# A new order of work on all engines of a software-pipelined attention kernel: the last query chunk earlier, the packing transfers in one row

### What is the reference?

```python
lin = lambda x, W: jnp.einsum('bsd,ed->bse', x, W)
q = _heads(lin(hidden_states, Wq), HEADS)
k = _heads(lin(enc, Wk), HEADS)
v = _heads(lin(enc, Wv), HEADS)
kv = _heads(lin(vip, Wk_vip), HEADS)
vv = _heads(lin(vip, Wv_vip), HEADS)
out = _sdpa(q, k, v).transpose(0, 2, 1, 3).reshape(b, sq, d)
vip_out = _sdpa(q, kv, vv).transpose(0, 2, 1, 3).reshape(b, sq, d)
out = lin(out, Wo)
vip_out = lin(vip_out, Wo_vip)
return out + VIP_SCALE * vip_out + residual
```

### What does the change do?

The bank maps of queries and guides get a new alternation, with the semaphore waits that go with it. Query chunk 4 moves on TensorE before pair 6 and behind guide 3, with ScalarE's and VectorE's evictions of it moved too, and the spreads and the halves of the output projection move later among the guides and values. SyncE issues all six packing transfers and the maxima in one row, ahead of `bring_heads` 1, and `bring_vip` is split in two halves with a wait of their own; the residual's load goes ahead of `pack_last`. `turn_max` moves ahead of half-output 2,0. GpSimd's and ScalarE's orders follow. No arithmetic and no transfer is added or taken away.

```diff
@@ -233,8 +233,8 @@
         kvip_bank = [v_flat[1], s_flat[0]]
         value_bank = [o_bank[0][:], o_bank[1][:], s_flat[0], s_flat[1]]
-        QUERY_AT = {True: (0, 1, 0, 1, 0), False: (0, 1, 0, 0, 0)}
-        GUIDE_AT = {True: (1, 0) * 5, False: (1, 1, 0, 1, 1, 0, 1, 0, 1, 0)}
+        QUERY_AT = {True: (0, 1, 0, 1, 0), False: (0, 1, 0, 1, 0)}
+        GUIDE_AT = {True: (1, 0) * 5, False: (1, 0, 0, 1) + (1, 0) * 3}
         sel_bank = {False: [o_bank[0][:], o_bank[1][:], o_bank[0][:]], True: [q_bank[0][:], q_bank[1][:], s_flat[0]]}
         out_bank = {(t, False): [o_bank[0], o_bank[1]] for t in range(BLK)}
         out_bank |= {(0, True): [o_bank[0], o_bank[1]], (1, True): [v_flat[0], v_flat[1]]}
@@ -347,13 +347,14 @@
                 reach(sp, tail_rdy, BATCHES * j + b)
                 sp.dma_start(o_all[0:REST, FULL, :], o_raw[32:HD, :, :]).then_inc(repacked, 16)
-            def bring_vip(j, b):
-
-                reach(sp, otlo_rdy[2], BATCHES * j + b)
-                for half in range(2):
-                    place = half ^ b
-                    sp.dma_start(o_all[place * VROWS:(place + 1) * VROWS, KC, :],
-                                 o_raw[SUM_AT + 2:KEPT, half * PAIRS:(half + 1) * PAIRS, :]).then_inc(repacked, 16)
+            def bring_vip(j, b, half):
+
+                u = BATCHES * j + b
+                sp.wait_ge(kept, PAIRS * u + (half + 1) * PAIRS // 2)
+                reach(sp, otlo_rdy[2], u)
+                place = half ^ b
+                sp.dma_start(o_all[place * VROWS:(place + 1) * VROWS, KC, :],
+                             o_raw[SUM_AT + 2:KEPT, half * PAIRS:(half + 1) * PAIRS, :]).then_inc(repacked, 16)
             def load_residual(j, b):
                 u = BATCHES * j + b
@@ -375,22 +376,21 @@
                 if not last:
                     sp.wait_ge(xlo_rdy, XPARTS * (u + 2))
                     load_x(j + 1, b)
+                if has_last(j, b):
+                    load_residual(*last_unit(j, b))
                 if more:
                     pack_last(nj, nb)
-                if has_last(j, b):
-                    load_residual(*last_unit(j, b))
                 bring_heads(j, b, 0)
                 if more:
-                    pack(nj, nb, 0)
+                    for a in range(PARTS):
+                        pack(nj, nb, a)
+                    bring_max(nj, nb)
                 bring_heads(j, b, 1)
-                if more:
-                    pack(nj, nb, 1)
-                    pack(nj, nb, 2)
-                    bring_max(nj, nb)
+                bring_vip(j, b, 0)
                 bring_heads(j, b, 2)
                 bring_sums(j, b)
+                bring_vip(j, b, 1)
                 bring_heads(j, b, 3)
-                bring_vip(j, b)
                 bring_tails(j, b)
                 if has_last(j, b):
                     store(*last_unit(j, b))
@@ -473,10 +473,8 @@
                     pe.wait_ge(qlo_rdy, c - 1)
                 elif c == 2:
                     pe.wait_ge(qlo_rdy, CHUNKS * u + 1)
-                elif c == 3:
-                    pe.wait_ge(qlo_rdy, CHUNKS * u + 3)
                 else:
-                    pe.wait_ge(guide_max, JOBS * u + 3)
+                    pe.wait_ge(guide_max, JOBS * u + {3: 1, 4: 3}[c])
                 m, at, bank = SIZES[c], STARTS[c], q_bank[QUERY_AT[first][c]]
                 terms = []
                 for kk in range(FULL):
@@ -498,10 +496,10 @@
                 if first and i < 2:
                     pe.wait_ge(qlo_rdy, 4 + i)
-                elif not first and i in (0, 2, 5):
-                    pe.wait_ge(qlo_rdy, CHUNKS * u + {0: 2, 2: 4, 5: 5}[i])
-                elif not first and i in (1, 3, 4):
-                    pe.wait_ge(guide_max, JOBS * u + {1: 1, 3: 2, 4: 4}[i])
+                elif not first and i in (0, 1, 3, 5):
+                    pe.wait_ge(qlo_rdy, CHUNKS * u + {0: 2, 1: 3, 3: 4, 5: 5}[i])
+                elif not first and i in (2, 4):
+                    pe.wait_ge(guide_max, JOBS * u + i)
                 else:
                     pe.wait_ge(guide_max, JOBS * u + i - 1)
                 bank = q_bank[GUIDE_AT[first][i]]
@@ -671,40 +669,40 @@
                 if not before:
                     pe.wait_ge(kdiag1_rdy, PARTS)
                 guide(nj, nb, 0)
+                values(j, b, 1)
+                last_spread(0)
+                last_spread(1)
                 scores(j, b, 3)
-                last_spread(0)
+                guide(nj, nb, 1)
                 queries(nj, nb, 3)
-                guide(nj, nb, 1)
-                values(j, b, 1)
-                last_spread(1)
+                guide(nj, nb, 2)
                 values(j, b, 2)
-                guide(nj, nb, 2)
+                last_spread(2)
+                scores(j, b, 4)
                 guide(nj, nb, 3)
-                scores(j, b, 4)
-                last_spread(2)
                 scores(j, b, 5)
                 queries(nj, nb, 4)
+                scores(j, b, 6)
                 guide(nj, nb, 4)
-                scores(j, b, 6)
                 values(j, b, 3)
+                guide(nj, nb, 5)
+                values(j, b, 4)
+                guide(nj, nb, 6)
                 last_output(0, 0)
-                guide(nj, nb, 5)
-                guide(nj, nb, 6)
-                values(j, b, 4)
+                guide(nj, nb, 7)
+                scores(j, b, 7)
                 last_output(0, 1)
-                scores(j, b, 7)
-                guide(nj, nb, 7)
+                guide(nj, nb, 8)
+                values(j, b, 5)
                 last_output(1, 0)
-                values(j, b, 5)
-                guide(nj, nb, 8)
+                guide(nj, nb, 9)
                 last_output(1, 1)
+                turn_max(nj, nb)
+                last_output(2, 0)
                 values(j, b, 6)
-                guide(nj, nb, 9)
-                last_output(2, 0)
-                turn_max(nj, nb)
                 last_output(2, 1)
+                values(j, b, 7)
                 last_output(3, 0)
-                values(j, b, 7)
                 last_output(3, 1)
             def text_keys(c, kk):
@@ -864,23 +862,29 @@
                     if second(j, b):
                         split_wo(c)
+                def next_split(part):
+                    if not last:
+                        split_x(j + 1, b, part)
+
                 low_probs(j, b, 0)
                 second_weights(0)
                 low_probs(j, b, 1)
                 second_weights(1)
                 low_probs(j, b, 2)
                 second_weights(2)
-                last_low(0)
                 low_probs(j, b, 3)
                 second_weights(3)
+                last_low(0)
                 last_low(1)
+                low_probs(j, b, 4)
                 last_low(2)
                 second_weights(4)
-                for k in range(4, PAIRS):
-                    low_probs(j, b, k)
-                if not last:
-                    for part in range(XPARTS):
-                        split_x(j + 1, b, part)
+                next_split(0)
+                low_probs(j, b, 5)
+                low_probs(j, b, 6)
+                next_split(1)
+                next_split(2)
+                low_probs(j, b, 7)
             def step(j, last):
                 for b in range(BATCHES):
@@ -987,40 +991,40 @@
                 next_queries(0)
                 exponentials(j, b, 0)
                 second_weights(0)
-                next_queries(1)
                 exponentials(j, b, 1)
                 second_weights(1)
+                next_queries(1)
                 if before:
                     split_inverse(*last_unit(j, b))
                 next_queries(2)
                 exponentials(j, b, 2)
                 second_weights(2)
                 keep(j, b, 0)
-                last_high(0)
-                next_queries(3)
                 exponentials(j, b, 3)
                 second_weights(3)
                 keep(j, b, 1)
+                last_high(0)
+                next_queries(3)
                 last_high(1)
                 exponentials(j, b, 4)
                 second_weights(4)
                 last_high(2)
+                keep(j, b, 2)
                 next_queries(4)
-                keep(j, b, 2)
-                keep(j, b, 3)
-                exponentials(j, b, 5)
                 if not last:
                     split_x(j + 1, b)
+                exponentials(j, b, 5)
+                keep(j, b, 3)
+                keep(j, b, 4)
                 first_weights(0, 0)
                 exponentials(j, b, 6)
-                keep(j, b, 4)
                 first_weights(0, 1)
+                keep(j, b, 5)
                 exponentials(j, b, 7)
-                keep(j, b, 5)
                 if more:
                     split_max(nj, nb)
+                first_weights(1, 0)
                 keep(j, b, 6)
-                first_weights(1, 0)
                 keep(j, b, 7)
                 first_weights(1, 1)
```

(21 more changed lines are left out.)

### Where does the old version spend its time?

One profiled execution on the slowest core, in us unless ns is written; L12 is line 12 of the kernel. 1 busy time (PEld: TensorE's weight loads), 2 busy tenths in 40 slices (PEclk: granted clock), 3 DMA queues, 4 the chain that ended last, 5 costly groups with the idle time before them and its releaser, 6 DMA issues.

```text
span 572.7 us, 10927 instructions
## 1 busy us (share of the span) xinstructions
PE 498.4 (87%) x3460; PEld 461.9 (81%) x3460; DVE 349.3 (61%) x739; ACT 295.9 (52%) x585; POOL 292.9 (51%) x253
## 2 busy tenths in 40 slices
PE   7899588799899897979897989899898989895847
PEld 5485576699899797979897989899897979895747
DVE  0364167759576775757484758576675767585451
ACT  0330276738374654747382838374564747372720
POOL 2342345947465563737363647465473737372611
PEclk9999799999989998999898999999898999898788
DMA  8964845345546464555545355546464555445232
GB/s 248 309 193 115 256 111 139 101 115 168 140 119 174 128 176 128 157 147 142 142 133 150 116 147 149 151 126 180 118 178 128 152 151 147 124 107 151 68 80 80
DMA packets 36611, 83.64 MB, mean 146 GB/s; under 512 B 4795, under 2 KB 20779, under 8 KB 36591
## 3 DMA queue, kind: packets, MB, share of 16 engines
q1 hardware_dynamic: 36591, 83.39, 53.0%
HBM read 30.68 MB, written 9.44 MB: 70 GB/s over the span
## 4 chain that ended last, share of the span: by engine, by line
PE 35%; SPq 26%; DMA 16%; issue 7%; DVE 6%; ACT 5%; POOL 4%; ACTq 0%; DVEq 0%; POOLq 0%
PE q_bank L489 14%; PE o_bank L601 8%; SPq L318 7%; DMA q_pack<-q_lo 7%; DMA q_pack<-rows 5%; SPq L343 4%; PE v_bank L547 4%; PE s_bank L535 4%; SPq L307 4%; SPq L320 3%; DVE r_pair L1104 3%; SPq L326 3%; DMA raw_q<-in_wq 2%; PE q_bank L508 2%; DMA o_all<-o_raw 2%
## 5 line engine op out<-in xcount | busy, mean ns | idle before, releaser
L812 POOL TENSOR_TENSOR p_lo<-p_raw,p_hi 128x512 fp32r<-128x512 f32 x128 | 164.7, 1288 | 210.0 <-ACT p_hi L925 209.9
L489 PE MATMUL q_bank<-x_hi,wq_hi 128*117 128x256 f32 (+1 forms) x400 | 120.4, 302 | 2.3 <-DVE wq_lo L1217 1.5
L924 ACT ACTIVATE p_raw<-s_bank 128x512 f32<-128x512 f32 x128 | 76.5, 598 | 72.9 <-PE s_bank L535 38.5
L489 PE MATMUL q_bank<-x_hi,wq_lo 128*117 128x256 f32 (+1 forms) x400 | 114.0, 293 | 0.0
L1090 DVE TENSOR_TENSOR o_raw<-v_bank,o_raw 36x512 f32<-36x512 f32 x128 | 86.1, 691 | 36.6 <-ACT o_raw L934 34.5
L1077 DVE TENSOR_REDUCE neg_max<-q_bank 128x3 f32<-128x360 f32 (+1 forms) x160 | 88.6, 554 | 29.3 <-PE q_bank L512 15.1
L601 PE MATMUL o_bank<-wo_hi,ot_hi 128*128 128x288 f32 x310 | 96.0, 310 | 8.2 <-POOL ot_lo L820 4.7
L489 PE MATMUL q_bank<-x_lo,wq_hi 128*117 128x256 f32 (+1 forms) x320 | 94.5, 295 | 0.0
L601 PE MATMUL o_bank<-wo_lo,ot_hi 128*128 128x288 f32 x310 | 91.1, 299 | 0.0
L535 PE MATMUL s_bank<-q_pack,k_pack 112*128 112x256 f32 x256 | 53.8, 306 | 40.6 <-DMA q_pack<-rows 20.3
L934 ACT COPY o_raw<-v_bank 46x512 f32<-46x512 f32 x128 | 73.7, 578 | 27.3 <-PE v_bank L547 25.3
(11 more groups left out here) (110 smaller groups left out, 888.9 us busy)
## 6 DMA issues: line engine op xcount, KB each, us to landing
q_pack<-q_hi SPq DMA_DIRECT2D x48, 360.0 KB
x_raw<-in_xt SPq DMA_DIRECT2D x16, 640.0 KB, 7.0
resid<-in_x SPq DMA_DIRECT2D x16, 576.0 KB, 4.1
q_pack<-q_lo SPq DMA_DIRECT2D x48, 180.0 KB
out<-resid SPq DMA_DIRECT2D x15, 576.0 KB, 6.3
o_all<-o_raw SPq DMA_DIRECT2D x64, 128.0 KB
o_all<-o_raw SPq DMA_DIRECT2D x48, 64.0 KB
raw_a<-in_wk SPq DMA_DIRECT2D x4, 288.0 KB, 5.4
```

Of the source, the lines that this page charges most:

```text
L489: mm = pe.matmul(bank[0:m, 0:TOK], w[0:k, kk, at:at + m], x[0:k, kk, :], start=(n == 0), stop=(n == len(terms) - 1))
L812: nc.gpsimd.tensor_tensor(p_lo[:, k % RING], p_raw[:, k % RING], p_hi[:, k % RING], ALU.subtract).then_inc(plo_rdy, 1)
L924: nc.scalar.activation(p_raw[:, k % RING], s_bank[k % 2][:], ACT.Exp, scale=SCALE)
```

### How long did it take before?

| What | Kernel before |
|---|---|
| median of three runs | 579.28 us |
| the profiled execution's own time | 574.52 us |
| its span | 572.7 us |
| TensorE matmul busy | 498.4 us (87%) |
| VectorE busy | 349.3 us (61%) |
| ScalarE busy | 295.9 us (52%) |
| GpSimd busy | 292.9 us (51%) |
| mean granted TensorE clock, share of full | 0.949 |
| chain that ended last, TensorE | 35% |
| chain that ended last, SyncE's queue | 26% |
| chain that ended last, transfers | 16% |

### Faster or slower?

The kernel now needs 4.2% less time.

The changed kernel takes 554.87 us (median of four runs, 551.08 to 557.94) against 578.61 us (four runs of the kernel before beside it). The ratio is 0.9582, with a 95% interval of 0.9508 to 0.9657.

The account below looks back on a forecast made before the run. TensorE was taken to bound the kernel, but not alone: at unit boundaries it waits on SyncE's transfers. Gains less give-back net 1 to 1.5 us over 15 units, some 18 us: 561 us, 8 chances in 10 for 543 to 581.

Parts of the forecast that it names:

- The place: Unit boundary: TensorE waits on SyncE's packing transfers and the maxima; most of about 3 us idle time should go.
- The packing transfers have drained when the maxima are issued: SyncE's queue at the unit boundary: packing transfers moved ahead are drained by the maxima's issue, gaining 1 to 2 us.
- 1 to 2 us from the earlier turning: Unit boundary: turning the maxima ahead of one more half of an output tile gains 1 to 2 us.
- The clock: TensorE after the boundary's idle time: low clock loses 2.7 us of full-clock work and should go where idle gets short.
- other boundaries are milder: Boundaries other than the one examined: milder, so the net gain counted is only 1 to 1.5 us over 15 units.
- What is given back: First spread: TensorE, arriving earlier, meets it before the later sums are ready and gives back 1 to 2 us.
- The sum: Whole kernel: net gain of 1 to 1.5 us over 15 units, some 18 us, giving 561 us.
- The other side: Mid-unit: spreads and half-outputs wait, 0.6 us more than won at the boundary, 588 us; slower by over 1%: 0.15.

### Why was the prediction right, and where it was not?

**Main cause.** The time is set by a loop from one unit's first scores to the next's: query chunk 4 is evicted, six packing transfers are issued, then the two with the maxima, they land, and the scores start. SyncE's new order shortened it by taking one transfer of heads out from among the packing transfers. With SyncE's order alone the kernel took 538.95 us (576.97 us before, ratio 0.9364); with the new compute orders alone 582.60 us (ratio 1.0134); with the full change but that transfer put back between the packing transfers 574.94 us, against 554.87 us. In this last run SyncE also waited 0.8 us per unit for a later addition on VectorE that the transfer needs, so its 20 us are not all the transfer's own; the run of SyncE's order alone doesn't have this difficulty, since in the kernel before SyncE stood idle for at most 0.13 us at that place.

**The place was right.** The prediction said that TensorE leaves the chain at the unit's boundary because packing transfers and maxima come late, and that the wait would shrink. It did: TensorE's waits there fell from 29.1 to 7.8 us in 12 units.

**"The packing transfers have drained when the maxima are issued", 1 to 2 us: right in kind, just under its lower edge, and incomplete.** The issue of the maxima went from 3.62 to 2.72 us, 0.90 us. The larger half was not named: the row of packing transfers itself went from 8.24 to 6.96 us, since one issue fewer stands in it. (That issue took 2.63 us at one boundary, but the packing transfer behind it then took 1.75 us to issue, and takes 2.84 us in the same place now.) Against both stands a landing 0.71 us longer.

**"1 to 2 us from the earlier turning": wrong.** The prediction took the turning of the maxima (TensorE's transposes, after which SyncE can send them) for the step that ends last. In the changed kernel SyncE is still issuing packing transfers when the maxima are ready (a gap of 0.04 us). Moving the turning back behind a half-output left the kernel at 551.31 us, ratio 0.9592 against 0.9582: the term is 0. Only with SyncE's order alone, where SyncE waited 1.4 us per unit for the maxima, did the turning end last. The row read for it gave the time of the turning and not what SyncE was doing then; the chain in the rows already ran through SyncE's transfers and not through the turning.

**The clock: right.** The prediction said the low clock would go with the idle time. Over the 12 units the busy time lost to it fell from 11.7 to 0.1 us, more than half of the 20 us won in them; the idle time gave 8.6 us. Its size for a single boundary, 2.7 us, holds for that boundary alone. The clock fell at seven of the 12, and 11.7 us in all are 1.0 us per unit, which the prediction allowed for with "other boundaries are milder".

**What is given back: right in size, wrong in place.** The prediction let TensorE meet the first spread too early, by 1 to 2 us, because of the later sums. That wait is gone. TensorE now waits 1.5 us per unit ahead of guide 5, for VectorE's low eviction of query chunk 4 (the low half of the split result). It stood behind the low tails before too, but these now take 1.27 us instead of 0.42 us, and the change put an addition of 0.69 us between. The first of the six packing transfers waits for the same eviction, so the loop lost some 0.9 us per unit: it starts 14.94 us after the unit's first scores, and 14.00 us with SyncE's order alone. With the addition alone moved behind the eviction the kernel took 544.52 us (ratio 0.9396), 10 us better than the change; with the low tails moved too it was 553.59 us: TensorE's pause had gone to the values of pair 4, which wait for that addition, 1.3 us per unit, and the clock fell in five of 12 units. The prediction had no term for the eviction's new place. The compute engines' new orders cost the difference between 0.9364 and 0.9582 of the time before, some 13 us, of which this one addition is about 10 us. The rest is within the spread of the runs.

**The sum.** That 561 us came so near to 554.87 us is in part luck: a term of 1 to 2 us that is 0 was made good by 1.28 us in the row of packing transfers, which the prediction did not name, and what was given back had its size but another cause: VectorE's eviction and not the first spread.

**The other side.** "Holding heads and sums behind the maxima makes spreads and half-outputs wait": it did not come. In the changed kernel no wait ahead of the spread shows, and with SyncE's order alone it is about what it was (4.6 us in 12 waits, 3.8 us in 10 before).

### What carries over to other kernels?

When a queue that one engine issues in order feeds the next stage, find which transfers the next stage waits for and let nothing else stand between them: one transfer of 128 KB among the packing transfers, with the wait for VectorE that it brought, cost 20 us here. Before crediting an earlier producer (the turning), ask whether the queue behind it is free to take its result. And split a change of many orders by engine: a third of what SyncE's part won was lost again to the compute engines' part, most of it because one addition that could wait stood ahead of an eviction that could not.

### What did the runs show of the hardware?

**A subtraction of two SBUF operands on VectorE waits out GpSimd's instruction.** The low tails (64 x 256, both operands in SBUF) take 0.42 us in the median before the change and with SyncE's order alone, 1.27 us in the median after it. GpSimd at that time in the changed kernel (timeline):

```profile
313.55 1.28 POOL L810 TENSOR_TENSOR p_lo<-p_raw,p_hi 128x512 fp32r<-128x512 f32 x1
```

The low tails started at 313.84 us, inside it, and ended at 315.11 us, 0.28 us after its end at 314.83 us. With SyncE's order alone they started at 278.76 us, ran 0.42 us, and ended at 279.18 us, again 0.28 us after a GpSimd subtraction that had started at 277.60 us and taken 1.30 us. In each of the 12 units of either kernel the distance is 0.27 to 0.30 us, wherever in GpSimd's instruction they start; so the 0.42 us are no undisturbed length either. The evictions beside them, with one operand in PSUM, never took over 0.43 us, also inside a GpSimd instruction: the one at 315.86 us took 0.42 us beside

```profile
315.66 1.27 POOL L799 TENSOR_TENSOR x_lo<-x_raw,x_hi 128x512 fp32r<-128x512 f32 x1
```

The Trainium skill, SBUF — State Buffer, Who interferes with whom, says that a VectorE instruction with two SBUF inputs contends with a GpSimd instruction that reads SBUF, and that the port pair the two engines share is an exclusive lock, where the order of issue decides who blocks; the traces agree, with the 0.28 us by which the low tails end after GpSimd. So new orders on two engines gave a new length to an instruction that was not changed.

**The length of TensorE's pause alone does not say whether its clock falls.** In the kernel before the granted clock stayed at 1.00 with a pause of 2.57 us and fell with one of 2.17 us, both ahead of a unit's first scores (timeline, then the stretch of 3 us):

```profile
372.87 0.73 PE L535 MATMUL s_bank<-q_pack,k_pack 112*128 112x256 f32 x4 [2.57 <-DMA q_pack<-rows]
372.00:375.00 3.00, 2.13 (x18) 2.14 (x19) 1.21 (x1) 1.09 (x2) 0.36 (x1) 1.00 0.49 99
...
402.45 0.94 PE L535 MATMUL s_bank<-q_pack,k_pack 112*128 112x256 f32 x4 [2.17 <-issue]
402.00:405.00 3.00, 2.55 (x13) 2.58 (x14) 1.68 (x1) 1.08 (x2) 0.76 (x1) 0.62 0.48 96
```

It fell to 0.50 (1.2 GHz) with one of 3.26 us at 309 us. Pauses of 1.3 us were followed by a fall (to 0.50 to 0.66 in the lowest stretch of 3 us) in five of 12 units of the kernel with the eviction first, while the changed kernel, with 1.5 us of waiting in one place, stayed at 1.00 in all of its 12 units. What else decides it stays open.

**A pause in front of a transfer's issue shortens the issue.** The two transfers of the maxima take 3.62 us to issue behind heads and packing transfers without a gap, 2.72 us behind packing transfers alone, 1.81 us after a gap of 0.99 us and 1.46 us after one of 1.41 us. After the longest gaps, 3 us in four units of the kernel with the eviction first, they took 1.43 to 1.44 us, no less. From the end of the packing row to the next unit's first scores, gap, issue and landing together took 7.09 us in the changed kernel and 7.06 us with the turning later. So SyncE's issue time is in part the backlog of the transfers ahead, and an engine that finishes a little later loses little: 1.2 us of later turning cost nothing.
